# Storing each bf16 part of Q and K once and building the stacked operands with twelve loads a group

**Profile.** One profiled execution on the slowest core, in us unless ns is written; L12 is line 12 of the kernel. 1 busy time (PEld: TensorE's weight loads), 2 busy tenths in 40 slices (PEclk: granted clock), 3 DMA queues, 4 the chain that ended last, 5 costly groups with the idle time before them and its releaser, 6 DMA issues.

```text
span 780.6 us, 17034 instructions
## 1 busy us (share of the span) xinstructions
PE 724.5 (93%) x6755; PEld 239.9 (31%) x6757; DVE 716.4 (92%) x813; ACT 639.5 (82%) x1224; POOL 356.3 (46%) x467
## 2 busy tenths in 40 slices
PE   2787898899999999999999999999999999999997
PEld 1554541232323232323232323232323232323244
DVE  6977789999999999999999999999999999999953
ACT  2656540799999999999999999999999999999983
POOL 3142328564646464646464646464646464645100
PEclk9899999999999999999999999999999999999998
DMA  5046342203030303030303230302032303030331
GB/s 155 20 145 190 122 133 80 43 3 69 7 68 6 68 6 68 7 68 5 69 5 68 60 69 6 68 6 68 6 69 59 69 5 69 6 68 6 83 97 55
DMA packets 52815, 44.37 MB, mean 57 GB/s; under 512 B 20064, under 2 KB 41840, under 8 KB 52736
## 3 DMA queue, kind: packets, MB, share of 16 engines
q1 hardware_dynamic: 52736, 43.29, 22.7%
HBM read 20.14 MB, written 23.09 MB: 55 GB/s over the span
## 4 chain that ended last, share of the span: by engine, by line
PE 54%; DVE 37%; SPq 3%; DMA 2%; issue 2%; ACT 2%; POOL 0%; ACTq 0%; DVEq 0%
DVE mx L784 29%; PE obank L1200 23%; PE mxbank L1122 22%; PE bank L1177 3%; SPq L333 2%; PE bank L1172 2%; DMA stacks_dram<-qk_p 2%; DVE amax_h L741 2%; PE bank L1157 1%; PE mxbank L1235 1%; DVE stats L610 1%; DMA x_all<-in_x 1%; PE mxbank L1092 1%; DVE h_all L734 1%; DVE late L726 1%
## 5 line engine op out<-in xcount | busy, mean ns | idle before, releaser
L784 DVE TENSOR_REDUCE mx<-mxbank 128x1 f32<-128x1024 f32 x512 | 586.2, 1210 | 17.3 <-PE mxbank L1122 16.0
L989 ACT ACTIVATE probs<-bank 128x512 f32<-128x512 f32 x1013 | 547.3, 598 | 24.6 <-PE bank L1157 15.5
L1122 PE MATMUL mxbank<-kst,qst 48*128 48x512 bf16 x1024 | 307.8, 381 | 16.0 <-DVE mx L784 14.0
L1200 PE MATMUL obank<-probs,v_g 128*32 128x256 f32 (+1 forms) x4000 | 321.2, 396 | 0.0
L1157 PE MATMUL bank<-qst,kst 51*128 51x512 bf16 x1013 | 306.1, 381 | 0.2
L1200 PEld LDWEIGHTS obank<-probs,v_g 128*32 128x32 f32 x4000 | 80.5, 108 | 202.4 <-issue 114.6
L1122 PEld LDWEIGHTS mxbank<-kst,qst 48*128 48x128 bf16 x1024 | 56.5, 94 | 218.4 <-DVE mx L784 170.4
L557 POOL TENSOR_TENSOR mrow<-mxT,zero 128x32 bf16<-128x32 f32 x32 | 8.0, 251 | 238.0 <-DVE mxT L792 238.0
L462 POOL TENSOR_SCALAR late<-late 128x704 f32<-128x704 f32 x96 | 72.5, 778 | 2.7
L1157 PEld LDWEIGHTS bank<-qst,kst 51*128 51x128 bf16 x1013 | 57.9, 94 | 13.8 <-ACT probs L989 12.3
L280 POOL TENSOR_TENSOR qk_p<-late,qk_p 128x512 bf16<-128x512 f32 x16 | 24.9, 1572 | 69.1 <-DVE probs L264 66.2
(11 more groups left out here) (135 smaller groups left out, 519.2 us busy)
## 6 DMA issues: line engine op xcount, KB each, us to landing
stacks_dram<-qk_p SPq DMA_DIRECT2D x96, 128.0 KB
qst<-stacks_dram SPq DMA_DIRECT2D x32, 192.0 KB, 4.1
kst<-stacks_dram SPq DMA_DIRECT2D x32, 192.0 KB, 4.6
o_dram<-o_e SPq DMA_DIRECT2D x15, 256.0 KB, 3.3
o_dram<-o_e SPq DMA_DIRECT2D x15, 224.0 KB, 3.8
x_all<-in_x SPq DMA_DIRECT2D x4, 512.0 KB, 6.0
out_y<-h_all SPq DMA_DIRECT2D x7, 256.0 KB, 2.3
rowmax_dram<-mrow SPq DMA_DIRECT2D x96, 8.0 KB
```

The lines of the kernel that those rows point to most:

```text
L784: nc.vector.tensor_reduce(mx[:, half, col:col + 1], mxbank[n % 2][:, :], AX_X, ALU.max).then_inc(max_read, 1)
L989: nc.scalar.activation(probs[:, slot(G, s), order(G, s)[j], :], ring(G, e)[:, :], ACT.Exp, scale=SCALE).then_inc(probs_ready, 1)
L1122: m = nc.tensor.matmul(mxbank[n % 2][:, s * 512:(s + 1) * 512], qst[64 * p:64 * p + KROWS, par, half, i, t * P:(t + 1) * P], kst[64 * p:64 ...
L1200: m = nc.tensor.matmul(obank[32 * k:32 * k + 32, cols], v_g[:, par, i:i + 2, :].rearrange("p a b -> p (a b)"), probs[:, slot(G, s), k, col ...
```

**Old kernel.**

| what | value |
|---|---|
| median of 3 runs | 785.51 us (785.03 to 798.0) |
| profiled execution | 782.35 us, span 780.6 us |
| busy in the span | PE 93%, DVE 92%, ACT 82%, POOL 46% |
| stores of parts | 96 issues of 128 KB, 570/571/908 ns each (min/median/max) |
| loads of stacks | 64 issues of 192 KB, 32 into qst and 32 into kst |
| group 0 loads of the next stack / group 7 loads of the next stack | start at 140.98 us / 415.12 us |
| row maxima, 12 in a row in group 7 | 13.66 us |

**Computes.**

```python
xn = layernorm(x)                                   # x: (4, 1024, 128) f32
q, k, v = split(xn @ W_qkv.T + b_qkv)               # 16 heads of size 8
att = softmax(q @ k.T / sqrt(8)) @ v                # (4, 16, 1024, 1024) scores
attn = att @ W_out.T + b_out
h = silu(fp4_linear(xn, w_gate)) * fp4_linear(xn, w_up)   # FF = 352
y = x + attn + fp4_linear(h, w_down)
# fp4_linear quantizes input and weight in blocks of 16 (max / 6 is the scale)
```

**Patch.** Each of the three parts of Q and of K is stored once, as soon as it is ready, in a DRAM tensor where a row holds both i and both halves. The order of the six pairs is changed so that Q has runs of equal parts and K ascending ones. A group's stack is loaded by 12 DMAs in place of 4; a run of one Q part is repeated by a broadcast source. In `qst` and `kst` the i and half dimensions change places. In the fill, GpSimd scales and splits unit 0 of h before it scales unit 1, and VectorE takes the maxima and inverses of unit 0 first.

```diff
-QPART = [0, 0, 1, 1, 0, 2]
-KPART = [0, 1, 0, 1, 2, 0]
+QPART = [0, 0, 0, 1, 1, 2]
+KPART = [0, 1, 2, 0, 1, 0]
+RUNS = ((0, 3, 0, 0), (3, 2, 1, 0), (5, 1, 2, 0))
-STACK_DMAS = 4
+STACK_DMAS = 12
...
-    stacks_dram = nc.dram_tensor("stacks_dram", (2, 2, 2 * GROUPS, KROWS, 2 * CW), BF16).ap()
+    stacks_dram = nc.dram_tensor("stacks_dram", (2, 2 * GROUPS, PARTS * HS, 2, 2, CW), BF16).ap()
...
             def store_parts(b, half):
                 c = b * 2 + half
-                for qk, order in enumerate((QPART, KPART)):
-                    sp.wait_ge(part3, c * 2 + qk + 1)
-                    for j, part in enumerate(order):
-                        dst = stacks_dram[qk, half, b * (2 * GB):(b + 1) * (2 * GB), HS * j:HS * (j + 1), :]
+                for part, ready in enumerate((part1, part2, part3)):
+                    for qk in range(2):
+                        sp.wait_ge(ready, c * 2 + qk + 1)
+                        dst = stacks_dram[qk, b * (2 * GB):(b + 1) * (2 * GB), HS * part:HS * (part + 1), :, half, :]
                         sp.dma_start(dst, qk_p[:, half, qk, part, :]).then_inc(parts_out[half], 16)
...
             def load_stacks(G, par):
                 for p in range(2):
-                    for qk, dst in enumerate((qst, kst)):
-                        sp.dma_start(dst[64 * p:64 * p + KROWS, par, :, :, :],
-                                     stacks_dram[qk, :, G * 2 + p, :, :].rearrange("h r t -> r h t")).then_inc(stacks_in, 16)
+                    for first, n, qpart, kpart in RUNS:
+                        row, rows = 64 * p + first * HS, n * HS
+                        src = stacks_dram[0, G * 2 + p, qpart * HS:(qpart + 1) * HS, :, :, :].rearrange("r i h t -> r (i h t)")
+                        if n > 1:
+                            src = src.unsqueeze(0).to_broadcast([n, HS, 4 * CW])
+                        sp.dma_start(qst[row:row + rows, par, :, :, :], src).then_inc(stacks_in, 16)
+                        src = stacks_dram[1, G * 2 + p, kpart * HS:(kpart + n) * HS, :, :, :].rearrange("r i h t -> r (i h t)")
+                        sp.dma_start(kst[row:row + rows, par, :, :, :], src).then_inc(stacks_in, 16)
...
@@ gpsimd, after the last third_parts
-            for u in range(2):
-                scales_h(u)
+            scales_h(0)
             split_h(0)
+            scales_h(1)
...
@@ vector, after the last chunk
-            maxima(0, 0, 0, 2)
-            gate(CHUNKS - 1, 0)
-            maxima(0, 0, 2, 3)
             h_maxima(0)
-            gate(CHUNKS - 1, 1)
-            maxima(0, 0, 3, 4)
+            maxima(0, 0, 0, 1)
+            h_inverses(0)
+            maxima(0, 0, 1, 2)
+            for k in range(CT):
+                gate(CHUNKS - 1, k)
+                maxima(0, 0, 2 + k, 3 + k)
             h_maxima(1)
-            gate(CHUNKS - 1, 2)
-            maxima(0, 0, 4, 5)
-            for u in range(2):
-                h_inverses(u)
-            gate(CHUNKS - 1, 3)
-            maxima(0, 0, 5, 16)
+            maxima(0, 0, 6, 11)
+            h_inverses(1)
+            maxima(0, 0, 11, 16)
             turn_maxima(0, 0)
...
@@ scalar, first_parts
-                    wait(act, parts_out[c % 2], c // 2 * (2 * NPAIR * 16))
+                    wait(act, parts_out[c % 2], c // 2 * (2 * PARTS * 16))
```

More of the change, by code:

```diff
@@ L351, in max_rows @@
                     src = rowmax_dram[half, :, 8 * p:8 * p + 8, :].rearrange("j n t -> j (n t)")
-                    sp.dma_start(qst[64 * p + KROWS:64 * p + SROWS, par, half, :, :], src).then_inc(qrow_in, 16)
+                    sp.dma_start(qst[64 * p + KROWS:64 * p + SROWS, par, :, half, :], src).then_inc(qrow_in, 16)
             def store_sums(G):
@@ L419, in _ @@
             for half in range(2):
-                sp.wait_ge(parts_out[half], 2 * NPAIR * 16)
+                sp.wait_ge(parts_out[half], 2 * PARTS * 16)
             load_stacks(0, 0)
@@ L425, in _ @@
             for half in range(2):
-                sp.wait_ge(parts_out[half], B * (2 * NPAIR * 16))
+                sp.wait_ge(parts_out[half], B * (2 * PARTS * 16))
             max_rows(0, 0, 0)
@@ L1122, in row_scores @@
                     m = nc.tensor.matmul(mxbank[n % 2][:, s * 512:(s + 1) * 512],
-                                         qst[64 * p:64 * p + KROWS, par, half, i, t * P:(t + 1) * P],
-                                         kst[64 * p:64 * p + KROWS, par, s, i, :], start=True, stop=True)
+                                         qst[64 * p:64 * p + KROWS, par, i, half, t * P:(t + 1) * P],
+                                         kst[64 * p:64 * p + KROWS, par, i, s, :], start=True, stop=True)
                     if s == 1:
@@ L1157, in scores @@
                     nc.tensor.matmul(ring(G, e)[:, :],
-                                     kst[64 * p:64 * p + SROWS, par, st // CT, i, st % CT * P:(st % CT + 1) * P],
-                                     qst[64 * p:64 * p + SROWS, par, half, i, :],
+                                     kst[64 * p:64 * p + SROWS, par, i, st // CT, st % CT * P:(st % CT + 1) * P],
+                                     qst[64 * p:64 * p + SROWS, par, i, half, :],
                                      start=True, stop=True).then_inc(score_psum, 1)
```

**Effect.** The kernel now needs 0.59% less time.

| | before | after |
|---|---|---|
| median, 13 runs each | 784.09 us | 780.03 us (775.43 to 793.42) |
| profiled execution | 782.35 us | 777.22 us |
| span of it | 780.6 us | 775.4 us |

The ratio is 0.9941, with a 95% interval of 0.9917 to 0.9966: faster by 0.6%, about a third of the forecast 13.5 us. Single executions of one program fall into levels some 10 to 15 us apart, and the ratio compares like with like.

The account below looks back on a forecast made before the run. The prediction took the fill to be held back by the kernel's own stores. Its terms, -17 + 4 - 2 = -15 us, shortened to -13.5 for small new waits, gave 772 us, 765 to 783 eight times in ten.

Parts of the forecast that it names:

- store waits: In the fill, ScalarE's five waits for part slots, 17.0 us in all, nearly all go: -17 us.
- a delay by the first twelve loads: In the fill, the first stack's loads, issued for about 5.5 us between chunks 1 and 2, delay chunk 2's stores: +4 us.
- the end of the fill: GpSimd begins unit 0 of h some 5 us earlier, closing a 3.6 us gap before the maxima; 2 us counted.
- nothing for the groups: In the groups, twelve issues of 0.45 us end in time by 1 to 2 us, so nothing is charged.
- a small allowance: Over the whole sum, -15 us is shortened to -13.5 us for small new waits.
- The strongest way to the other side: Twelve loads land after step 4 of each group: 2 us in 15 groups adds 30, about 802 us; slower had 0.07.

**Why the prediction was right in its direction and wrong in its size.**

The forecast was 772 us with a range of 765 to 783, as -17 us of store waits, +4 for a delay by the first twelve loads, -2 at the end of the fill, nothing for the groups, and a small allowance. The measured median is 780.03 us against 784.09: inside the range, which is 18 us wide, and in the forecast direction, but 4 us of gain and not 13.5.

**The main cause: the fill did gain its 13 us, and some 60% of it was given back, by stack loads that arrive late in the groups and by the first group.** In the profiles the first score of group 0 moved from 142.32 to 129.24 us (-13.1). Group 0 took 3.2 us more, and what follows it took 4.6 us more; the span fell by 5.2. The sum had nothing for either, and together they are 7.8 of the 8.3 us that separate the forecast 13.5 us from the 5.2. With the Q loads taking distinct rows in place of a broadcast, the kernel took 772.59 us, ratio 0.9848, its groups came every 39.09 us as before, and TensorE's waits for the stack (14, of 7.2 us in all) were gone.

- *The store waits: right in the main.* ScalarE's waits for the slots of the part buffer were forecast to fall from 17.0 us with one wait of about 4 us coming back, because the first stack's loads are issued ahead of chunk 2's stores; they fell to 2.0 us in one wait, at that place. Only 13.1 us of the 15.0 reached the first score; a chunk takes 9.64 us where the forecast reckoned with 9.1. The reason was half right. The gain came from starting the stores of the first two parts early, not from halving their number: with all twelve stores a chunk kept but started by part, the waits were 1.6 us. So storing once did nothing more for these waits, and the twelve loads that pay for it weren't needed for this.

- *The loads in the groups: the step that failed most.* The forecast took "twelve issues of 0.45 us, the last a small transfer" to end 1 to 2 us in time for a first use 9.8 us after the first issue, and charged nothing. It priced the issues and took the transfers for as quick as the old ones. In the changed kernel a broadcast issue took up to 0.77 us, and the stack was complete 5.2 us after the last, 32 KB issue, 11.85 us after the first; in the kernel before, TensorE first used the stack 10.85 us after the first issue. The strongest way to the other side named in the forecast, late loads in every group, was the right mechanism, at 0.3 us a group (4.6 us over 15) and not 2 us. It is the broadcast and not the number of issues: with four loads a group, Q's two by broadcast, all issued within 2.7 us, TensorE waited in all 14 groups between 150 and 740 us, 18.3 us in all, and the kernel took 793.04 us. While its last Q load was on its way the 16 DMA engines had a mean busy share of 0.12 to 0.13, the work of two, at some 50 GB/s; behind the four loads of the kernel before the share was 1.00. The Trainium skill ("DMA: Bandwidth & Descriptors", section "Rules for kernel authors") says that a source that begins with a repeated dimension of c copies keeps the whole DMA on at most c engines. The runs agree: Q's last load repeated its rows twice, and the share is that of two engines; which ones they are the profile does not show.

- *The end of the fill: wrong sign.* 2 us were counted for GpSimd starting on unit 0 of h earlier, so that it takes up the turned maxima at once. The gap before the row maxima did close, but it didn't set the start of group 0: after the change TensorE's lead of row scores, paced by VectorE, ended at about 129.0 us, while the stores of the row maxima had begun at 122.22. The new order also made VectorE wait 1.90 us for GpSimd, which was still busy with the third parts. Alone in the kernel before, the reorder gave 786.84 us, ratio 1.0026 (1.0011 to 1.0041), 2 us slower: in its profile the first score came 0.6 us later and group 0 lasted 42.0 us in place of 38.2. What it is worth in the changed kernel at full clock no run shows.

- *The start of group 0: not in the sum, and brought in by the reorder.* Before the change, ScalarE's copies and 1.28 us table load for exp ran while TensorE stood idle for 1.42 us, with the load of the row maxima issued at 140.36 us and on its way. After it the row maxima are early, group 0 starts at once, and TensorE stops after its first scores, for 1.21 us, until the table is there and the first exps are done (131.91 us); from 132.5 us its clock is granted at half for 6.8 us. With one small exp moved to 106.9 us the stall was gone, the clock stayed at full, and group 0 lasted 38.3 us in place of 41.5. With the stall at full clock it was 39.6. The reorder alone, in the kernel before, brought the same stop of 1.21 us and 6.8 us at half clock. That the stall brings the clock down is not shown: five kernels with the new order had the same stop of 1.21 us, and in the one with Q's loads from distinct rows the clock stayed at full.

- *The clock at the end of the fill: outside the forecast, and its cause open.* With the old order put back into the changed kernel, all five runs took 789 to 793 us, and the profile has half clock from 110.5 us for 41 us. With early stores and the old order nine of ten runs took 784 to 787 us, with the same picture, and one 771.83. With early stores and the new order the runs took 771.63 to 784.01 us, and the profiled one had the full clock there. The mean granted clock of every execution tells the two kinds apart: of those with early stores and the old order 14 of 15 had 0.964 to 0.970, of those with early stores and the new order 5 of 33 had 0.967 to 0.974 (among them the profile of the kernel with the small exp, with half clock from 109.7 us), and all others had 0.984 or more. So in a fill that has become short the new order keeps the clock far more often, and there the reorder is a guard, while in the old fill it is a loss. Why the order does this was not found.

**What to carry to other kernels.**

Price a load by how its transfer runs and not by its issue and bytes alone: look for a short repeated dimension at the front of the source, and compare the time at which the last one lands with the first use of the tile. When a buffer comes free late, first start each store as soon as its data are there; cutting their number may not be needed. A gap that closes uncovers what it hid: before forecasting an earlier start, list what else ran in that gap (here an activation table load) and move it into an idle stretch. Both repairs at once, Q's loads from distinct rows and the small early exp, were not run together.

**What the runs showed of the hardware that was not expected.**

- A load whose source repeats its rows twice ran at a DMA share of 0.12 to 0.13 and some 50 GB/s, two of 16 engines' worth.
- A broadcast load costs more issue time too: 0.77 us for 24 rows by repetition of 8, against 0.30 us for 24 distinct rows (K's, too, take 0.37 to 0.45 us), at the same 96 KB.
- The granted clock fell to half behind stops of TensorE of little over 1 us at the start of group 0 (6.8 us in two kernels, 3.4 and 10.2 us in two others), and in others stood at half for 34 to 41 us while TensorE was busy nearly all the time (34.51 of 35 us). With the long stretch the lead ran at TensorE's pace, and the first score came at 142.4 to 144.1 us, against 129.2 to 132.0 us with full clock. A stop of 1.21 us left the clock at full in one kernel, and so did one of 1.42 us in the kernel before.
- The table load took 1.28 us, and the first exp followed 0.02 us after it (129.96 + 1.28, and 131.26). The Trainium skill ("ScalarE: Activation LUTs", section "What ACT_TABLE_LOAD costs") gives the load 1283 ns, which the trace confirms, and a drain of some 1380 ns with it, which does not show here: the copies before the load ended at 129.94 us, 0.02 us ahead of it.
